# New keys' probabilities of a batch's two heads laid side by side, with one transpose for both

## The chip, the cores and the metric

The kernel runs on one core of one Trainium2 chip. The metric is the device time of one execution in microseconds (us). A profile of one execution gives the start and the length of every instruction on TensorE (PE), VectorE (DVE), ScalarE (ACT), GpSimd (POOL) and the queue of SyncE (SP).

## The reference

The input x is (64, 32, 512): 64 batches of 32 tokens. The kernel adds a paged attention layer and then a small per-session convolution layer. Nearly all the work is in the attention:

```python
q = rope(rmsnorm(x @ Wq.T)); k = rope(rmsnorm(x @ Wk.T)); v = x @ Wv.T      # 32 query heads, 8 key heads, D = 128
k_all = concat([k_cache[block_table], k]);  v_all = concat([v_cache[block_table], v])   # 512 cached + 32 new keys
scores = where(valid, q @ k_all.T / sqrt(D), -1e30)
o = softmax(scores) @ v_all
x = x + o @ Wo.T
```

A key head serves 4 query heads. "New keys" are the 32 keys of the batch's own tokens. They stand beside the 512 cached keys (`L`), which makes 544 (`KEYS`).

## The kernel before

The work is cut into 64 tiles: 4 pairs of key heads (`p`) times 16 groups of 4 batches (`t`), so a tile holds 4 x 32 = 128 tokens. A tile has 8 units (`u`, 0 to 7): unit u is batch u // 2 of the tile and head u % 2 (`hk`) of the pair. A unit's rows are 4 query heads x 32 tokens = 128 partitions, its columns the 544 keys. Even units are the first head of a batch, odd units the second.

A unit goes through these steps, each line of the profile with the function that it stands in:

- `scores` (L1247 by the helper `product`): 6 matmuls into the two banks pS. There is one pS, so the scores of u + 1 wait for `masked` of u (v_max). The first scores of units 0 and 1 also wait for the tile's turned queries (v_qtl).
- `masked` (L959, DVE): adds the mask, scales, keeps the row's extreme in BIAS, and writes PB, which has two halves, one for even and one for odd units.
- `exp` (L762, ACT), in place in PB, then `norm` (DVE): the reciprocal (L972) and the multiplication (L974).
- `pt` (PE): 4 transposes of 128 x 128 for the cached keys into bank pPT (L1320), and one for the 32 new keys into bank pPN (L1321). It is issued one unit late, so pt(u - 1) stands right behind scores(u).
- ACT's `pt` (L746) copies pPT to PTS, and DVE's `pn` (L985) copies pPN to PN at the partitions of the batch, b * 32 and up.
- `pv` (L1339 for the cached keys, 8 instructions; L1340 for the new ones, 2), two units late, into pO. It waits for the DVE step `otl` of the unit before it.
- ACT's `oth` and DVE's `otl` (L942, OTL<-pO) take pO away as a high and a low part.

Between these steps PE has, in every unit, 6 or 8 matmuls of 512 columns (L1247 into pF) for the projections of the next tile (`PROJ`) or the output product of the tile before (`OUTP`), and in units 5, 6 and 0 the transposes of queries and keys into pQ (`qt`, L1292). DVE has the squares, the normalisation (L1003), the rotation (L1013), the low parts `qtl` (L942, QTL<-pQ) and one addition to ACC a tile (`add`, L1040). POOL has the powers, the rotation sums and the gathers of cached values. SP and ACT issue the loads of cached keys.

Each engine's order is written out by hand, in its function `tile`, as a loop over u. On PE a unit is: scores(u), pt(u - 1), qt(T, 2) in unit 0, projections or output product, qt of the next tile, pv(u - 2). On DVE a unit is: masked(u), otl(u - 3), pn(u - 1), in odd units the next batch's `mask` (L946), norm(u), and then the rest: in unit 0 qtl(T, 2) and add, in unit 6 L1003, L1013 and qtl. The weights are exchanged in four tiles around each change of pair (the last two tiles of a pair and the first two of the next), with more work on ACT, DVE and POOL. The last tile has no next tile to project.

Of the kernel before, what the change touches and what calls it, by code (L numbers as in the profile page):

```python
# [15 lines left out]
L = NPP * PSIZE  # L16
# [10 lines left out]
WC = QC + KC + VC  # L27
SLOTS_K = NPP + 1
CHUNK = 8
CHUNKS = PAGES // CHUNK  # L30
# [33 lines left out]
def cond_resid_kernel(nc, x, xT, wqkv, wo, norm_w, kT, vc, pages, table, lens, lens_b, sess_c, sess_b, chan, seq,  # L64
                      w_sess, b_sess, w2, b2, cst, out):
    ctx = ExitStack()
    with ctx:
# [10 lines left out]
        XH, XL = sb("XH", [P, CH, P], F32R), sb("XL", [P, CH, P], F32R)  # L78
        KK = sb("KK", [P, BT, SLOTS_K, 2, 2, S], F32R)
        VV = sb("VV", [P, BT, BLK, VC])  # L80
# [3 lines left out]
        PLACE = sb("PLACE", [B, NP * NPP], I32)  # L84
        PB = sb("PB", [P, 2, KEYS])
        PB4 = PB[:, :, 0:L].rearrange("p i (n k) -> p i k n", k=BLK)
        PTS = sb("PTS", [P, 2, BLK, P])
# [11 lines left out]
        QN, U, V = QU[:, 0:QC + KC], QU[:, QC + KC:2 * (QC + KC)], QU[:, 2 * (QC + KC):]  # L99
        MASK = sb("MASK", [P, 2, KEYS])  # L100
        ACC = sb("ACC", [P, HID])
# [14 lines left out]

        ANG = PB[:, :, :].rearrange("p i k -> p (i k)")[:, 0:NT * HALF]
        TURNS = PN[:, :, :].rearrange("p u k -> p (u k)")
        SIN = MASK[:, :, :].rearrange("p i k -> p (i k)")[:, 0:NT * HALF]
        TABS = VV[:, 2:4, :, :].rearrange("p b (t h) c -> p b t (h c)", h=2).rearrange("p b t (c d) -> p b t c d", d=D)  # L120
# [12 lines left out]
        Z = VF[:, 3072:4096].rearrange("p (i n) -> p i n", i=2)  # L133
        Y = PB[:, :, :].rearrange("p i k -> p (i k)")[:, 0:1024].rearrange("p (i n) -> p i n", i=2)
        HB = [a.rearrange("p (h n) -> p h n", h=2)
# [84 lines left out]
        def done(T, u):  # L220

            return T * UN + (u + 1)

        def third(j):
# [122 lines left out]
        def load_k(e, p, t, b, lo, hi):  # L347


            row = bass.at_runtime_partition(PLACE[0:1, bass.ds(p * NPP + lo, hi - lo)], t * BT + b)  # L350
            _, places = nc.values_load_multi_w_load_instructions(
                row, engines=(e.engine,), min_val=0, max_val=(NP * PAGES - 1) * PAGE_BYTES,
                skip_runtime_bounds_check_because="the DMA itself checks its address against kd")
            for i, at in enumerate(places):
                e.dma_start(KK[:, b, lo + i, :, :, :].rearrange("p h l k -> p (h l k)").bitcast(U8),  # L355
                            kd_bytes[bass.ds(at, PAGE_BYTES)].rearrange("(d n) -> d n", d=P)).then_inc(d_k[b], 16)
# [256 lines left out]
        def _(pool):  # L613
# [14 lines left out]
            def new_keys(T, b, start=False):  # L628

                if b == 0:  # L630

                    pool.wait_ge(v_qtl, T * 3 + 1)
                if not start:

                    pool.wait_ge(t_s, done(T - 1, 2 * b + 1))

                pool.sem_inc(g_step, 1)
                nc.gpsimd.tensor_copy(KK[:, b, NPP, :, :, :],
                                      KN[:, :, :, b * S:(b + 1) * S].rearrange("p l h s -> p h l s")).then_inc(g_new, 1)
# [104 lines left out]
        def _(act):  # L744
# [14 lines left out]
            def exp(T, u):  # L759

                act.wait_ge(v_max, done(T, u))
                nc.scalar.activation(PB[:, u % 2, :], PB[:, u % 2, :], ACT.Exp, bias=BIAS[:, u:u + 1], scale=-1.0,  # L762
                                     accum_out=RSUM[:, u:u + 1]).then_inc(a_exp, 1)
# [67 lines left out]
            for k in (4, 5):  # L831
                first_wh(k)
            act.wait_ge(v_angle, 1)
            nc.scalar.activation(SIN, ANG, ACT.Sin).then_inc(a_sin, 1)
            act.wait_ge(v_angle, 2)
            nc.scalar.activation(TURNS, TURNS, ACT.Sin).then_inc(a_sin, 1)
# [94 lines left out]
        def _(dve):  # L931
# [12 lines left out]
            def mask(T, t, b):  # L944

                nc.vector.tensor_scalar(MASK[:, b % 2, 0:L], RAMP[:, :], LENB[:, bass.ds(t * BT + b, 1)], 0.0,  # L946
                                        ALU.add, ALU.min).then_inc(v_mask, 1)
# [5 lines left out]
            def masked(T, u):  # L953

                dve.wait_ge(t_s, done(T, u))
                dve.wait_ge(v_mask, T * BT + (u // 2 + 1))

                dve.sem_inc(v_step, 1)
                nc.vector.tensor_tensor_reduce(out=PB[:, u % 2, :], in0=pSC, in1=MASK[:, u // 2 % 2, :], scale=-SCALE, scalar=3e38, op0=ALU.add, op1=ALU.min,  # L959
                                               accum_out=BIAS[:, u:u + 1]).then_inc(v_max, 1)  # L960
# [8 lines left out]
            def norm(T, u):  # L969

                dve.wait_ge(a_exp, done(T, u))
                nc.vector.reciprocal(RS[:, u:u + 1], RSUM[:, u:u + 1]).then_inc(v_rs, 1)  # L972
                dve.wait_ge(v_rs, done(T, u))
                nc.vector.tensor_scalar(PB[:, u % 2, :], PB[:, u % 2, :], RS[:, u:u + 1], None, ALU.mult).then_inc(v_norm, 1)  # L974

# [4 lines left out]
            def pn(T, u):  # L980

                dve.wait_ge(t_pt, done(T, u))
                u %= UN
                b = u // 2
                nc.vector.tensor_copy(PN[b * S:(b + 1) * S, u, :], pPN[0:S, 0:P]).then_inc(v_pn, 1)  # L985

# [127 lines left out]
            link(nc.vector.memset(PN[:, :, :], 0.0))  # L1114
            link(nc.vector.memset(MASK[:, :, L:KEYS], 0.0))
            mask(0, 0, 0)
# [3 lines left out]
            def tile(p, T, t, par, ahead, nxt, c):  # L1120
                first = known(T) == 0
                for u in range(UN):
                    masked(T, u)
                    if not (first and u < 3):
                        otl(T, u - 3, par)
                    if not (first and u < 1):
                        pn(T, u - 1)
                    if u % 2:
                        if ahead or u < UN - 1:
                            mask(T, t, u // 2 + 1)  # L1130
                        elif nxt:
                            mask(T + 1, 0, 0)
                    norm(T, u)
                    if u == 0 and not first:
# [44 lines left out]
            def after(T):  # L1179
                otl(T, -3, 0)  # L1180
                pn(T, -1)
                otl(T, -2, 0)
# [53 lines left out]
        def _(pe):  # L1236
# [58 lines left out]
            def scores(T, u, par):  # L1295
# [10 lines left out]
                for lo, hi in ((0, EDGE), (EDGE, SLOTS_K)):  # L1306
                    kh, kl = (KK[:, b, lo:hi, hk, i, :] for i in range(2))
                    dst = pSC[:, lo * S:hi * S].rearrange("p (n s) -> p n s", s=S)
# [3 lines left out]
            def pt(T, u, wait_bank):  # L1312

                pe.wait_ge(v_norm, done(T, u))
                if wait_bank:

                    pe.wait_ge(a_pt, done(T, u - 1))
                    pe.wait_ge(v_pn, done(T, u - 1))
                for k in range(BLK):
                    turn(pPT[:, k * P:(k + 1) * P], PB4[:, u % 2, k, :], IDENT[:, :])  # L1320
                turn(pPN[0:S, 0:P], PB[:, u % 2, L:KEYS], IDENT[:, :]).then_inc(t_pt, 1)  # L1321

            def pv(T, u, par, wait_bank=True, wait_p=False):

                if wait_p:

# [11 lines left out]
                for k in range(BLK):  # L1338
                    mm(pO[:, 0:P], VV[:, b, k, hk * D:(hk + 1) * D], PTS[:, u % 2, k, :], start=(k == 0), stop=False)  # L1339
                mm(pO[:, 0:P], VN[:, par, hk * D:(hk + 1) * D], PN[:, u, :], start=False, stop=True).then_inc(t_pv, 1)  # L1340

# [163 lines left out]
```

## Time and profile before

| what | value |
|---|---|
| median of 3 runs | 2395.96 us (2394.3 to 2399.76) |
| profiled execution, its own time | 2397.58 us |
| its span in the profile | 2395.8 us |
| mean granted TensorE clock | 0.987 |
| PE matmul busy | 96% of the span |
| DVE busy | 76% |
| ACT, POOL busy | 48%, 47% |
| chain of work that ended last | PE 85%, DVE 7% |

How to read it: the busy share of PE counts matmuls whose ends are modelled, so it says that PE is rarely empty, not that it works at its peak. The chain of work that ended last goes back from the last instruction, at each step to what released it. Its pieces on PE are counted from the end of one group of matmuls to the end of the next, which makes their lengths the cost in PE's own stream. In the timeline an instruction's length also has its pipeline in it, so neighbours overlap.

### The profile page before, as it was taken

To read this page: it belongs to the slowest core of one execution; us is meant where nothing else is said; L and a number is where in the kernel's file an instruction comes from. 1 tells how busy PE (TensorE), PEld (TensorE's weight loads), DVE (VectorE), ACT (ScalarE), POOL (GpSimd) and SP (SyncE) were. 2 spreads that over 40 slices of the span, in tenths; PEclk is the share of its full clock that TensorE was granted. 3 is DMA by queue.
4 is the path that set the end of the run, shared out by engine and by line. 5 is a ranking of instruction groups with operands and counts; after the bars stand their busy time and mean duration, and the time that the engine had idled before them with its cause. 6 is when DMAs were issued, how large, how long until landed. Compare 5 with 4: busy or idle time off the path is not lost.

```text
span 2395.8 us, 59098 instructions
## 1 busy us (share of the span) xinstructions
PE 2289.9 (96%) x15361; PEld 2065.5 (86%) x15361; DVE 1822.5 (76%) x5844; ACT 1140.0 (48%) x2725; POOL 1127.6 (47%) x1344
## 2 busy tenths in 40 slices
PE   3599999999999999999999999999999999999996
PEld 2489999999889999999898999999898999999981
DVE  7577877777887787777778777777788777777767
ACT  3254444445554444444554444444555444444445
POOL 6244544454554454445555445444545544544450
PEclk7799999999999999999999999999999999999999
DMA  8887777778887877877888777777787777776753
GB/s 252 276 238 227 222 221 228 216 221 242 239 254 221 235 216 217 229 221 225 250 234 246 226 228 219 216 230 223 232 249 236 220 214 212 208 210 203 223 163 128
DMA packets 723457, 537.31 MB, mean 224 GB/s; under 512 B 78752, under 2 KB 638128, under 8 KB 723248
## 3 DMA queue, kind: packets, MB, share of 16 engines
q1 hardware_dynamic: 538224, 330.11, 46.8%
q0 software_dynamic: 37408, 134.78, 19.0%
q10 hardware_dynamic: 147680, 70.84, 10.5%
q8 instruction: 48, 0.79, 0.1%
q14 instruction: 97, 0.79, 0.1%
HBM read 492.43 MB, written 47.19 MB: 225 GB/s over the span
## 4 chain that ended last, share of the span: by engine, by line
PE 85%; DVE 7%; SPq 2%; ACT 2%; issue 2%; DMA 1%; ACTq 1%; POOL 0%; DVEq 0%; POOLq 0%
PE pF L1247 34%; PE pO L1339 18%; PE pS L1247 15%; PE pPT L1320 9%; PE pO L1340 4%; PE pQ L1292 3%; PE pPN L1321 2%; SPq L355 1%; DVE PB L959 1%; ACT PB L762 1%; ACTq L355 1%; DVE QU L993 0%; DMA TAB<-tabd 0%; DVE PB L1068 0%; DVE PB L974 0%
## 5 line engine op out<-in xcount | busy, mean ns | idle before, releaser
L762 ACT ACTIVATE PB<-PB,BIAS 128x544 f32<-128x544 f32 x512 | 384.4, 751 | 680.4 <-DVE BIAS L959 680.0
L959 DVE CUSTOM_DVE_ANT_0 PB<-pS,MASK 128x544 f32<-128x544 f32 x512 | 369.9, 722 | 340.2 <-PE pS L1247 337.5
L1339 PEld LDWEIGHTS pO<-PTS,VV 128*128 128x128 f32 x4096 | 526.3, 192 | 60.6 <-DVE OTL L942 27.8
L1339 PE MATMUL pO<-PTS,VV 128*128 128x128 f32 x4096 | 543.3, 276 | 21.2 <-DVE OTL L942 20.5
L624 POOL DMA_INDIRECT VV<-in_vc,IDXC x256 | 269.9, 1054 | 565.8 <-PE pO L1340 368.8
L1247 PE MATMUL pS<-KK,QTH 128*128 128x288 f32 (+1 forms) x2048 | 456.1, 312 | 1.4 <-DVE QTL L942 0.9
L645 POOL TENSOR_TENSOR RSTD<-RV,EXPO 128x4 f32<-128x4 f32 (+1 forms) x192 | 185.3, 965 | 488.3 <-DVE RV L997 488.3
L1247 PE MATMUL pF<-WH,XH 128*128 128x512 f32 x768 | 316.2, 412 | 46.1 <-DVE WL L942 29.4
L1320 PE MATMUL pPT<-IDENT,PB 128*128 128x128 f32 x2048 | 333.8, 286 | 2.5 <-DVE PB L974 2.3
L1247 PEld LDWEIGHTS pS<-KK,QTH 128*128 128x128 f32 x2048 | 321.5, 191 | 2.3 <-issue 2.0
L1247 PE MATMUL pF<-WH,XL 128*128 128x512 f32 x768 | 315.5, 411 | 0.0
L1247 PE MATMUL pF<-WL,XH 128*128 128x512 f32 x768 | 309.3, 403 | 0.0
L974 DVE TENSOR_SCALAR PB<-PB,RS 128x544 f32<-128x544 f32 x512 | 285.3, 557 | 18.1
L1247 PE MATMUL pS<-KK,QTL 128*128 128x288 f32 (+1 forms) x1024 | 297.8, 291 | 0.0
L746 ACT ACTIVATE PTS<-pPT 128x512 f32<-128x512 f32 x512 | 296.5, 579 | 0.3 <-PE pPN L1321 0.3
L657 POOL TENSOR_TENSOR QU<-QU,TAB 128x512 f32<-128x512 f32 (+1 forms) x192 | 254.8, 1327 | 80.8 <-DVE QU L1003 72.1
L1320 PEld LDWEIGHTS pPT<-IDENT,PB 128*128 128x128 f32 x2048 | 287.9, 209 | 4.0 <-DVE PB L974 3.9
L746 ACT ACTIVATE OTH<-pO 128x128 fp32r<-128x128 f32 x512 | 140.8, 275 | 235.9 <-PE pO L1340 221.5
L1247 PE MATMUL pF<-WOH,OTH 128*128 128x512 f32 x512 | 213.6, 417 | 0.7 <-DVE OTL L942 0.7
L1247 PEld LDWEIGHTS pF<-WH,XH 128*128 128x128 f32 x768 | 146.5, 191 | 70.9 <-DVE XL L942 17.7
L1247 PE MATMUL pF<-WOL,OTH 128*128 128x512 f32 x512 | 207.5, 405 | 0.0
L1247 PE MATMUL pF<-WOH,OTL 128*128 128x512 f32 x512 | 202.7, 396 | 0.0
(110 smaller groups left out, 3877.3 us busy)
## 6 DMA issues: line engine op xcount, KB each, us to landing
KK<-kd SPq DMA_DIRECT2D x3088, 64.0 KB
KK<-kd ACTq DMA_DIRECT2D x1008, 64.0 KB
ACC<-accd SPq DMA_DIRECT2D x64, 256.0 KB
accd<-ACC SPq DMA_DIRECT2D x64, 256.0 KB
XR<-in_xT SPq DMA_DIRECT2D x63, 256.0 KB
TAB<-tabd SPq DMA_DIRECT2D x63, 256.0 KB
kd<-KOUT SPq DMA_DIRECT2D x26, 512.0 KB, 4.4
STAGE<-in_wqkv SPq DMA_DIRECT2D x13, 512.0 KB
```

The lines of the kernel that those rows point to most:

```text
L624: nc.gpsimd.indirect_dma_start(out=VV[:, b, :, :].rearrange("p k c -> p (k c)"), out_offset=None, in_=vc, in_offset=bass.IndirectOffsetOnA ...
L645: nc.gpsimd.tensor_tensor(RSTD[:, h0:h0 + n], RV[:, h0:h0 + n], EXPO[:, 0:n], ALU.pow).then_inc(g_rstd, 1)
L657: nc.gpsimd.tensor_tensor(u, by_head(QN[:, cols], n), c, ALU.mult).then_inc(g_u, 1)
L746: return nc.scalar.activation(dst, src, ACT.Copy, **kw)
L762: nc.scalar.activation(PB[:, u % 2, :], PB[:, u % 2, :], ACT.Exp, bias=BIAS[:, u:u + 1], scale=-1.0, accum_out=RSUM[:, u:u + 1]).then_inc( ...
L959: nc.vector.tensor_tensor_reduce(out=PB[:, u % 2, :], in0=pSC, in1=MASK[:, u // 2 % 2, :], scale=-SCALE, scalar=3e38, op0=ALU.add, op1=ALU ...
L974: nc.vector.tensor_scalar(PB[:, u % 2, :], PB[:, u % 2, :], RS[:, u:u + 1], None, ALU.mult).then_inc(v_norm, 1)
L1247: last = mm(dst, a, b, start=(i == 0), stop=(i == total - 1))
L1292: last = turn(pQ[:, h * P:(h + 1) * P], U[:, (h0 + h) * D:(h0 + h + 1) * D], IDENT[:, :])
L1320: turn(pPT[:, k * P:(k + 1) * P], PB4[:, u % 2, k, :], IDENT[:, :])
L1339: mm(pO[:, 0:P], VV[:, b, k, hk * D:(hk + 1) * D], PTS[:, u % 2, k, :], start=(k == 0), stop=False)
L1340: mm(pO[:, 0:P], VN[:, par, hk * D:(hk + 1) * D], PN[:, u, :], start=False, stop=True).then_inc(t_pv, 1)
```

## The change

For even units PB now holds the 32 new keys first and the 512 cached ones behind them; for odd units it is the other way round. The odd unit's half of PB stands in front, so the new keys of both heads of a batch are 64 neighbouring columns. One transpose, issued with the odd unit, turns both into partitions 0 to 63 of pPN: the odd unit's at 0 to 31, the even unit's at 32 to 63. pt of an even unit has 4 transposes, that of an odd unit 5.

The even unit's mask result overwrites columns that this transpose reads, so masked(u) of an even u waits for pt(u - 1). DVE's copy is pn(u - 2) in every unit in place of pn(u - 1). PE's pv waits for it ahead of its last matmul. In odd units DVE does norm(u) ahead of the mask of the next batch. There is one mask with 32 zeros on each side in place of two. In KK a batch has 18 places: the first head's new keys are at the front, the second head's at the end. At the start the sine is written over the angles, and ACT does it after both angle tensors are made.

```diff
@@ layouts
+PLACES_K = NPP + 2
-        KK = sb("KK", [P, BT, SLOTS_K, 2, 2, S], F32R)
+        KK = sb("KK", [P, BT, PLACES_K, 2, 2, S], F32R)
-        PB = sb("PB", [P, 2, KEYS])
-        PB4 = PB[:, :, 0:L].rearrange("p i (n k) -> p i k n", k=BLK)
+        PB = sb("PB", [P, 2 * KEYS])
-        MASK = sb("MASK", [P, 2, KEYS])
+        MASK = sb("MASK", [P, S + KEYS])
-        SIN = MASK[:, :, :].rearrange("p i k -> p (i k)")[:, 0:NT * HALF]
+        SIN = ANG
+        def probs(u):
+            return PB[:, KEYS:2 * KEYS] if u % 2 == 0 else PB[:, 0:KEYS]
+
+        def cached(u, k):
+
+            base = KEYS + S if u % 2 == 0 else 0
+            return PB[:, base:base + L].rearrange("p (n k) -> p k n", k=BLK)[:, k, :]
@@ load_k (SyncE and ScalarE queues), new_keys (GpSimd)
-                e.dma_start(KK[:, b, lo + i, :, :, :].rearrange("p h l k -> p (h l k)").bitcast(U8),
+                e.dma_start(KK[:, b, 1 + lo + i, :, :, :].rearrange("p h l k -> p (h l k)").bitcast(U8),
-                nc.gpsimd.tensor_copy(KK[:, b, NPP, :, :, :],
+                ends = KK[:, b, :, :, :, :].rearrange("p n h l s -> p (n h) (l s)")[:, 0:2 * PLACES_K:2 * PLACES_K - 1, :]
+                nc.gpsimd.tensor_copy(ends.rearrange("p h (l s) -> p h l s", l=2),
                                       KN[:, :, :, b * S:(b + 1) * S].rearrange("p l h s -> p h l s")).then_inc(g_new, 1)
@@ ScalarE: exp works on probs(u); at the start
-            act.wait_ge(v_angle, 1)
+            act.wait_ge(v_angle, 2)
             nc.scalar.activation(SIN, ANG, ACT.Sin).then_inc(a_sin, 1)
-            act.wait_ge(v_angle, 2)
             nc.scalar.activation(TURNS, TURNS, ACT.Sin).then_inc(a_sin, 1)
@@ VectorE: mask, masked, norm, pn
-                nc.vector.tensor_scalar(MASK[:, b % 2, 0:L], RAMP[:, :], LENB[:, bass.ds(t * BT + b, 1)], 0.0,
+                nc.vector.tensor_scalar(MASK[:, S:S + L], RAMP[:, :], LENB[:, bass.ds(t * BT + b, 1)], 0.0,
                 dve.wait_ge(t_s, done(T, u))
+                if u % 2 == 0 and not (known(T) == 0 and u == 0):
+
+
+                    dve.wait_ge(t_pt, done(T, u - 1))
                 dve.wait_ge(v_mask, T * BT + (u // 2 + 1))
-                nc.vector.tensor_tensor_reduce(out=PB[:, u % 2, :], in0=pSC, in1=MASK[:, u // 2 % 2, :], scale=-SCALE, scalar=3e38, op0=ALU.add, op1=ALU.min,
+                nc.vector.tensor_tensor_reduce(out=probs(u), in0=pSC,
+                                               in1=MASK[:, (0 if u % 2 == 0 else S):][:, 0:KEYS], scale=-SCALE, scalar=3e38, op0=ALU.add, op1=ALU.min,
                                                accum_out=BIAS[:, u:u + 1]).then_inc(v_max, 1)
-                dve.wait_ge(t_pt, done(T, u))
+                hk = u % 2
+                dve.wait_ge(t_pt, done(T, u + 1 - hk))
                 u %= UN
                 b = u // 2
-                nc.vector.tensor_copy(PN[b * S:(b + 1) * S, u, :], pPN[0:S, 0:P]).then_inc(v_pn, 1)
+                nc.vector.tensor_copy(PN[b * S:(b + 1) * S, u, :], pPN[(1 - hk) * S:(2 - hk) * S, 0:P]).then_inc(v_pn, 1)
@@ VectorE: order of a unit
-                    if not (first and u < 1):
-                        pn(T, u - 1)
+                    if not (first and u < 2):
+                        pn(T, u - 2)
+                    norm(T, u)
                     if u % 2:
                         if ahead or u < UN - 1:
                             mask(T, t, u // 2 + 1)
                         elif nxt:
                             mask(T + 1, 0, 0)
-                    norm(T, u)
@@ TensorE: scores, pt, pv
-                    kh, kl = (KK[:, b, lo:hi, hk, i, :] for i in range(2))
+                    kh, kl = (KK[:, b, lo + hk:hi + hk, hk, i, :] for i in range(2))
-                    pe.wait_ge(v_pn, done(T, u - 1))
+                    if u % 2:
+                        pe.wait_ge(v_pn, done(T, u - 2))
                 for k in range(BLK):
-                    turn(pPT[:, k * P:(k + 1) * P], PB4[:, u % 2, k, :], IDENT[:, :])
-                turn(pPN[0:S, 0:P], PB[:, u % 2, L:KEYS], IDENT[:, :]).then_inc(t_pt, 1)
+                    last = turn(pPT[:, k * P:(k + 1) * P], cached(u, k), IDENT[:, :])
+                if u % 2:
+
+
+                    last = turn(pPN[0:2 * S, 0:P], PB[:, L:L + 2 * S], IDENT[:, :])
+                last.then_inc(t_pt, 1)
+                if not wait_p:
+
+                    pe.wait_ge(v_pn, turned)
                 mm(pO[:, 0:P], VN[:, par, hk * D:(hk + 1) * D], PN[:, u, :], start=False, stop=True).then_inc(t_pv, 1)
```

## Rows read from the trace of the kernel before

**Rows 1.** The page, part 1: engine, busy us, share of the span, instructions

```profile
PE 2289.9 (96%) x15361; PEld 2065.5 (86%) x15361; DVE 1822.5 (76%) x5844; ACT 1140.0 (48%) x2725; POOL 1127.6 (47%) x1344
```

**Rows 2.** Chain that ended last, 1000 to 1040 us: start, us, what

```profile
1025.74 0.11 PE pPN L1321
...
1032.69 0.76 PE pS L1247 x6
...
1033.94 0.11 PE pPN L1321
...
1038.22 0.49 PE pPT L1320 x4
```

**Rows 3.** Groups by line, engine PE: busy us, mean ns | idle before

```profile
L1321 PE MATMUL pPN<-IDENT,PB 128*32 128x128 f32 x512 | 139.7, 273 | 0.0
```

**Rows 4.** Timeline of DVE, units 6, 7, 0, 1: start us, us, instruction

```profile
1025.75 0.71 DVE L959 CUSTOM_DVE_ANT_0 PB<-pS,MASK 128x544 f32<-128x544 f32 x1
...
1029.36 0.69 DVE L942 TENSOR_TENSOR QTL<-pQ,QTH 128x512 fp32r<-128x512 f32 x1
1029.97 0.71 DVE L959 CUSTOM_DVE_ANT_0 PB<-pS,MASK 128x544 f32<-128x544 f32 x1
...
1030.61 0.29 DVE L942 TENSOR_TENSOR OTL<-pO,OTH 128x128 fp32r<-128x128 f32 x1
...
1033.75 0.72 DVE L959 CUSTOM_DVE_ANT_0 PB<-pS,MASK 128x544 f32<-128x544 f32 x1 [0.44 <-PE pS L1247]
...
1035.60 0.50 DVE L974 TENSOR_SCALAR PB<-PB,RS 128x544 f32<-128x544 f32 x1
1036.02 0.68 DVE L942 TENSOR_TENSOR QTL<-pQ,QTH 128x512 fp32r<-128x512 f32 x1
...
1038.44 0.72 DVE L959 CUSTOM_DVE_ANT_0 PB<-pS,MASK 128x544 f32<-128x544 f32 x1 [1.14 <-PE pS L1247]
```

**Rows 5.** Timeline of PE, first score matmul of unit 1

```profile
1037.20 0.52 PE L1247 MATMUL pS<-KK,QTH 128*128 128x288 f32 x2
```

**Rows 6.** Chain that ended last, 2296 to 2342 us, where PE waited for DVE

```profile
2301.82 0.68 DVE QTL L942
...
2305.09 0.21 DVE OTL L942
...
2305.35 1.16 PE pO L1339 x8
...
2306.73 0.78 PE pS L1247 x6
```

**Rows 7.** Timeline of PE there, the matmul that waited for QTL

```profile
2302.64 0.50 PE L1247 MATMUL pS<-KK,QTH 128*128 128x288 f32 x2 [0.89 <-DVE QTL L942]
```

**Rows 8.** Timeline of DVE: copy to partitions 0 to 31, copy to 32 to 63

```profile
1004.43 0.27 DVE L985 COPY PN<-pPN 32x128 f32<-32x128 f32 x1
1004.63 0.47 DVE L946 TENSOR_SCALAR MASK<-RAMP,LENB 128x512 f32<-128x512 f32 x1
...
1013.20 0.28 DVE L985 COPY PN<-pPN 32x128 f32<-32x128 f32 x1
1013.51 0.49 DVE L946 TENSOR_SCALAR MASK<-RAMP,LENB 128x512 f32<-128x512 f32 x1
```

**Rows 9.** Waits of DVE: us in total, times, longest

```profile
DVE RS L972 <- ACT PB L762: 109.5, 258, 0.9
```

**Rows 10.** Timeline of DVE, the output sum at the start of tiles 14, 15, 17, 18

```profile
577.84 0.68 DVE L1040 TENSOR_TENSOR ACC<-pF,ACC 128x512 f32<-128x512 f32 x1
...
616.53 0.68 DVE L1040 TENSOR_TENSOR ACC<-pF,ACC 128x512 f32<-128x512 f32 x1
...
686.19 0.68 DVE L1040 TENSOR_TENSOR ACC<-pF,ACC 128x512 f32<-128x512 f32 x1
...
722.85 0.68 DVE L1040 TENSOR_TENSOR ACC<-pF,ACC 128x512 f32<-128x512 f32 x1
```

**Rows 11.** Chain that ended last in tile 14

```profile
592.72 0.73 DVE PB L959
```

More of the change, by code:

```diff
@@ L115, in cond_resid_kernel @@
         IDXW = sb("IDXW", [P, NT], U32)
-        ANG = PB[:, :, :].rearrange("p i k -> p (i k)")[:, 0:NT * HALF]
+        ANG = PB[:, 0:NT * HALF]
         TURNS = PN[:, :, :].rearrange("p u k -> p (u k)")
-        SIN = MASK[:, :, :].rearrange("p i k -> p (i k)")[:, 0:NT * HALF]
+        SIN = ANG
         TABS = VV[:, 2:4, :, :].rearrange("p b (t h) c -> p b t (h c)", h=2).rearrange("p b t (c d) -> p b t c d", d=D)
@@ L133, in cond_resid_kernel @@
         Z = VF[:, 3072:4096].rearrange("p (i n) -> p i n", i=2)
-        Y = PB[:, :, :].rearrange("p i k -> p (i k)")[:, 0:1024].rearrange("p (i n) -> p i n", i=2)
+        Y = PB[:, 0:1024].rearrange("p (i n) -> p i n", i=2)
         HB = [a.rearrange("p (h n) -> p h n", h=2)
@@ L761, in exp @@
                 act.wait_ge(v_max, done(T, u))
-                nc.scalar.activation(PB[:, u % 2, :], PB[:, u % 2, :], ACT.Exp, bias=BIAS[:, u:u + 1], scale=-1.0,
+                nc.scalar.activation(probs(u), probs(u), ACT.Exp, bias=BIAS[:, u:u + 1], scale=-1.0,
                                      accum_out=RSUM[:, u:u + 1]).then_inc(a_exp, 1)
@@ L973, in norm @@
                 dve.wait_ge(v_rs, done(T, u))
-                nc.vector.tensor_scalar(PB[:, u % 2, :], PB[:, u % 2, :], RS[:, u:u + 1], None, ALU.mult).then_inc(v_norm, 1)
+                nc.vector.tensor_scalar(probs(u), probs(u), RS[:, u:u + 1], None, ALU.mult).then_inc(v_norm, 1)
             def kl(c):
@@ L1114, in _ @@
             link(nc.vector.memset(PN[:, :, :], 0.0))
-            link(nc.vector.memset(MASK[:, :, L:KEYS], 0.0))
+            link(nc.vector.memset(MASK[:, 0:S], 0.0))
+            link(nc.vector.memset(MASK[:, S + L:S + KEYS], 0.0))
             mask(0, 0, 0)
@@ L1180, in after @@
                 otl(T, -3, 0)
+                pn(T, -2)
                 pn(T, -1)
@@ L1317, in pt @@
                     pe.wait_ge(a_pt, done(T, u - 1))
-                    pe.wait_ge(v_pn, done(T, u - 1))
+                    if u % 2:
+                        pe.wait_ge(v_pn, done(T, u - 2))
                 for k in range(BLK):
-                    turn(pPT[:, k * P:(k + 1) * P], PB4[:, u % 2, k, :], IDENT[:, :])
-                turn(pPN[0:S, 0:P], PB[:, u % 2, L:KEYS], IDENT[:, :]).then_inc(t_pt, 1)
+                    last = turn(pPT[:, k * P:(k + 1) * P], cached(u, k), IDENT[:, :])
+                if u % 2:
+                    last = turn(pPN[0:2 * S, 0:P], PB[:, L:L + 2 * S], IDENT[:, :])
+                last.then_inc(t_pt, 1)
             def pv(T, u, par, wait_bank=True, wait_p=False):
+                turned = done(T, u)
                 if wait_p:
```

## The prediction

> **What bounds the kernel now.** I read the page first: PE is busy for 96% of the span, DVE for 76% [rows 1]. Whether PE is really the bound is told by the chain that ended last. Between 1000 and 1040 us it is PE alone, piece behind piece without a gap, and its pieces give the price of each group in PE's own stream [rows 2]. Third, DVE's sum into ACC, once a tile, is a clock for the tiles: 34.83 us on average in tiles 15 and 16, but 38.69 and 36.66 us in tiles 14 and 17, around the change of pair [rows 10]. So a tile costs what PE costs, except where the weights change, where DVE and ACT set the pace. The last question is how much room DVE leaves. Its timeline shows the start of each masked [rows 4], and the last tile, where PE has little work, shows what a PE that waits for DVE looks like [rows 6, 7].
>
> **What is removed.** Today every unit has a transpose into pPN, 512 in all [rows 3]; half of them go, four in each of 64 tiles, from pt of units 0, 2, 4 and 6. In the chain one costs 0.11 us [rows 2]. A tile gains 4 x 0.11 = 0.44 us, all of it on the path. The remaining one has 64 columns of weights in place of 32. Four transposes with 128 cost 0.49 us [rows 2], 0.12 each, so width costs at most 0.01 us, and I leave it out. The row of the group gives 273 ns as the mean length of one [rows 3], but that has the pipeline in it; that price is a rival below. The Trainium skill, "TensorE: Matmul & The Clock Gate", Part 4 (PE-mode transpose), gives about 275 ns for a 128 x 128 transpose in one kernel's context. The trace agrees as to length, and its chain says that the next one starts long before; by the page's figure as a price the 256 would bring 70 us instead of 28.
>
> **What is added: masked of even units waits for pt(u - 1).** PE issues that right behind scores(u). In unit 0 the scores end at 1033.45 (1032.69 + 0.76) and the transposes at 1034.05 (1033.94 + 0.11) [rows 2]. DVE starts masked 0.30 us after the scores' end there (1033.75), and 0.22 us in unit 1 (1038.22 to 1038.44) [rows 2, 4]. I take 0.26 for the new wait as well, with both as ends. In units 2 and 4 PE has 8 long matmuls between pt and pv, and DVE had idle time; otl then still comes ahead of pv, so I cost them nothing. If that cover goes, it is as in the last tile. Two places have a chain without slack.
>
> *Unit 0, turned queries.* masked(0) would start at 1034.31, 0.56 us later. exp, the reciprocal, norm and QTL follow it in series, so QTL ends at 1036.70 + 0.56 = 1037.26 [rows 4]. Then comes a second cost. A copy into PN that goes to partitions 32 to 63 lets the next instruction, the mask, start 0.31 us after the copy's start; one that goes to partitions 0 to 31 lets it start after 0.20 us [rows 8]. So going back to another group of partitions holds the next instruction for about 0.1 us. After the change the copy in even units reads pPN at partitions 32 to 63, and the next DVE instruction that reads a bank is QTL, at partition 0, which now overlaps norm by 0.08 us [rows 4]. The trace has no such case on the reading side; I bound it by 0 and 0.11 and take 0.10, since the writing side shows it: 1037.36. A waiting PE starts 0.14 us after QTL's end (2302.50 to 2302.64) [rows 6, 7]: 1037.50, against 1037.20 today [rows 5]. Stall 0.30 us, ends 0.16 and 0.34.
>
> The Trainium skill, "VectorE: DVE Perf Modes", section on two Vector instructions with no wait between them, says that an instruction is held until all earlier ones are finished when its input starts in another quadrant of partitions than the last one read from the same memory. By that rule the 0.10 us is there; without it the sum below would be 9 us less.
>
> *Units 6 and 7, the low part ahead of pv.* The transposes in unit 6 end at 1025.85 [rows 2], so masked(6) starts at 1026.11 instead of 1025.75, 0.36 us later. DVE then works in series through norm, L1003, L1013 and QTL to masked(7), which follows QTL without a gap (1029.36 + 0.69 against 1029.97) [rows 4]. The hold on QTL adds 0 to 0.10; I take 0.07. The OTL behind masked(7) ends at 1030.90 + 0.43 = 1031.33 [rows 4]. A PE that waited for OTL has pv done 1.43 us after OTL's end (2305.30 to 2306.73) [rows 6]: 1032.76. Today it is 1032.69 [rows 2], and without the transpose of pt(6) it would be 1032.58. Stall 0.18 us, ends 0.07 and 0.25.
>
> *The other new wait,* v_pn ahead of pv's last matmul: the copy follows OTL at once, and pv's first 8 instructions take 0.9 us or more, so they hide it. The shift of pn from u - 1 to u - 2 costs nothing for the same reason. The mask behind norm in odd units makes DVE idle while exp runs, as in the even units now: 258 waits of together 109.5 us [rows 9], 0.4 us each. In units 1, 5 and 7 idle time takes that up. In unit 3 DVE would be done just as the later masked(4) may start, so I take 0, and keep 0.4 us as the end for a rival.
>
> *Moved only:* the cached keys' DMAs and POOL's copy of the new keys have other addresses and the same number, size, queue and waits; the two sines at the start run while DVE still splits weights. Nothing each.
>
> **The sum.** A normal tile: -0.44 + 0.30 + 0.18 = +0.04 us, ends -0.21 and +0.15. 55 tiles are normal (2 to 62 less six around the three changes of pair): +2 us, ends -12 and +8. In tile 14 the chain passes through masked of unit 4 at 592.72 [rows 11] and then through DVE and ACT in series; it starts about 0.5 us later, and the mask, no longer hidden behind exp, adds 0.4 us. Tile 17 takes the 0.5 us alone. Three changes of pair: +4 us, ends 0 and +7. In the last tile PE waits for OTL in nearly every unit [rows 6], so units 0, 2 and 4 cost 0.56 us each, less 0.44: +1 us. Tiles 0 and 1 wait for transfers: 0. Together +7 us, ends -11 and +16. The profiled execution took 2397.58 us, which makes 2404.6. It was 1.6 us above the median of the runs shown, so against the median of 2395.96 I say 2403.
>
> **The rivals.** My own case, two new stalls a tile that eat the transposes: 0.42, at 2403.
>
> *No hold on QTL* (0.27). The stalls are 0.20 and 0.11, a tile gains 0.13 us, 7 us in all, less the 5 of the other tiles: 2394, no change. For it: no row shows the hold on the reading side. Against it: the writing side does.
>
> *The waits fit* (0.12). DVE has 24% idle, and if masked's delay were absorbed in front of both waits, 55 x 0.44 = 24 us come, less 5: 2377. Against it: both chains are in series in the rows.
>
> *DVE becomes the bound, clearly slower* (0.15). Its place is masked(6) behind unit 5, and masked(4) behind unit 3: norm ahead of the mask adds 0.4 us to DVE's work there. If this exceeds the 0.4 to 0.6 us by which masked is late anyway, the rest comes on top in unit 7. At 0.3 us a tile that is 16 us more: 2419. It decides once the stalls of a tile pass 0.5 us.
>
> *A transpose costs PE its full length* (0.02). 4 x 0.27 = 1.09 us a tile [rows 3]: -1.09 + 0.48 makes -0.61, 55 times -34, and 5: 2367. The chain speaks against it [rows 2]. The page on TensorE named above gives this figure.
>
> That the change doesn't do what it says (a pair's transpose dearer than 0.12 us) is bounded by the width above and is in the rest, 0.02.
>
> **Numbers.** The likeliest case gives 2403. The range of 2383 to 2415 has my case, the one without the hold, and half of the DVE case; it leaves out 0.2. My own case alone goes from 2394 to 2412. A measurement of this kernel can tell 0.2%, 4.8 us, from no change: 2391.2 to 2400.8. My case is slower in 6 of 10 and else no change, the one without hold is no change in 7 of 10 and else faster. So slower 0.42, same 0.36, faster 0.22.
>
> **What would show it.** L1321 with 256 instructions and 64 columns; the tile clock at 34.85 to 35.0 us; PE waiting for QTL in unit 0 and for OTL in unit 7, 0.2 to 0.3 us each; masked of even units released by PE's pPN and 0.6 us behind the scores; QTL in unit 0 starting behind norm's end instead of 0.08 us ahead of it. A tile clock of 34.4 would prove me wrong about both stalls, one of 35.2 or more would put the bound on DVE.

## The result and the profile after

The changed kernel takes 2423.1 us (median; 2422.12 to 2427.01) beside 2395.52 us for the kernel before on the same chip: ratio 1.0112, 95% interval 1.01 to 1.0124. It is 27.6 us slower. Its profiled execution took 2422.14 us with a span of 2420.3 us, at a granted clock of 0.987 as before. So the two profiled executions stand 24.6 us apart.

PE does less and DVE does no more, as a view of the page shows: parts 1 and 4, to be held against [rows 1].

```profile
PE 2288.7 (95%) x15105; PEld 2044.6 (84%) x15105; DVE 1816.2 (75%) x5845; ACT 1127.7 (47%) x2725; POOL 1124.3 (46%) x1344
...
PE 57%; DVE 19%; issue 11%; ACTq 5%; ACT 4%; SPq 2%; DVEq 1%; DMA 1%; POOL 0%; POOLq 0%
```

256 instructions of PE are gone. But the chain that ended last was 85% PE and 7% DVE, and is now 57% PE and 19% DVE, with 11% "issue": time in which an engine waited for nothing that the profile shows. The bound has gone from one engine's throughput to a ring of several engines' answers. Busy shares say nothing of that: DVE's share even fell.

The group of the paired transpose, by line (busy us, mean ns | idle before), answers to [rows 3]:

```profile
L1345 PE MATMUL pPN<-IDENT,PB 128*64 128x128 f32 x256 | 69.8, 273 | 0.0
```

Half the instructions, twice the columns, the same mean length: the doubled width cost nothing.

The clock of the tiles, DVE's sum into ACC in the timeline of DVE, answers to [rows 10]:

```profile
1012.62 0.68 DVE L1058 TENSOR_TENSOR ACC<-pF,ACC 128x512 f32<-128x512 f32 x1
...
1048.12 0.68 DVE L1058 TENSOR_TENSOR ACC<-pF,ACC 128x512 f32<-128x512 f32 x1
...
1083.25 0.68 DVE L1058 TENSOR_TENSOR ACC<-pF,ACC 128x512 f32<-128x512 f32 x1
```

Two kinds of tile: 35.50 us and 35.13 us, against 34.86 before. The longer kind are mostly the tiles in which DVE also splits a chunk of keys for the next pair (its low part, KOUT; 25 such instructions in the run). Laid out over the whole run, from the 64 starts of this sum in both kernels:

| part of the run | forecast, us | measured, us |
|---|---|---|
| up to the first sum | 0 | +0.9 |
| normal tiles | +2 (55 tiles) | +19.0 (48 tiles: 29 by 0.27, 19 by 0.59) |
| around the three changes of pair | +4 | +4.4 (12 tiles) |
| last tile | +1 | +1.0 |
| the rest | 0 | -0.7 |

So the term that was wrong is that of a normal tile. (The forecast's normal tiles count all but the two around each change; the measured ones leave out four there and tile 62.) Where in a tile? The timeline of PE, the first matmul of scores of units 6, 7, 0 and 1, with pO and the paired transpose between, answers to [rows 5]:

```profile
1003.58 0.51 PE L1267 MATMUL pS<-KK,QTH 128*128 128x288 f32 x2
...
1006.52 1.16 PE L1365 MATMUL pO<-PTS,VV 128*128 128x128 f32 x8
...
1007.66 0.52 PE L1267 MATMUL pS<-KK,QTH 128*128 128x288 f32 x2
...
1008.99 0.27 PE L1345 MATMUL pPN<-IDENT,PB 128*64 128x128 f32 x1
...
1012.85 0.38 PE L1267 MATMUL pS<-KK,QTH 128*128 128x288 f32 x1 [0.19 <-DVE QTL L953]
```

From unit 7's scores to the next tile's first it is 4.08 us, against 3.88 before; from unit 0 to unit 1 it is 5.19 against 4.75. Units 1, 3 and 5 became 0.11 to 0.14 us shorter each (at the median unit 1 is 4.20 against 4.33). That is all of the change: 3 x 0.12 gained, 0.20 and 0.44 lost, +0.28 us.

The timeline of DVE there, masked of unit 6, of unit 7 with the OTL behind it, masked, norm and QTL of unit 0, answers to [rows 4]:

```profile
1001.23 0.72 DVE L974 CUSTOM_DVE_ANT_0 PB<-pS,MASK 128x544 f32<-128x544 f32 x1 [0.52 <-PE pPN L1345]
...
1005.54 0.71 DVE L974 CUSTOM_DVE_ANT_0 PB<-pS,MASK 128x544 f32<-128x544 f32 x1
...
1006.18 0.29 DVE L953 TENSOR_TENSOR OTL<-pO,OTH 128x128 fp32r<-128x128 f32 x1
...
1009.64 0.72 DVE L974 CUSTOM_DVE_ANT_0 PB<-pS,MASK 128x544 f32<-128x544 f32 x1 [0.73 <-issue]
...
1011.48 0.50 DVE L990 TENSOR_SCALAR PB<-PB,RS 128x544 f32<-128x544 f32 x1
1012.01 0.69 DVE L953 TENSOR_TENSOR QTL<-pQ,QTH 128x512 fp32r<-128x512 f32 x1
```

Follow unit 0. The paired transpose ends at 1009.26 (1008.99 + 0.27) and masked starts at 1009.64, 0.38 later, where I had taken 0.26. QTL starts at 1012.01, behind norm's end at 1011.98 and not ahead of it: 2.37 us after masked, where it was 2.27. QTL ends at 1012.70 and PE starts 0.15 later. Unit 7's pO starts at 1006.52, as soon as OTL is done (1006.47), and is now the stretched form of 1.16 us that [rows 6] showed for a waiting PE.

Why 0.38? The chain that ended last shows the queue of DVE in that gap (start, us, what; DVEq is a wait or register instruction that it works off):

```profile
1009.31 0.02 DVEq L970
...
1009.38 0.05 DVEq L971
...
1009.49 0.02 DVEq L973
1009.51 0.13 issue
1009.64 0.12 DVE PB L974
```

L970 is the new wait. L971 and L973, at the lines of the wait for the mask and of the step count, stand behind it. They are worked off only once L970 has been, and masked starts 0.26 us after L971. But these two stand ahead of masked in the kernel before as well, in even units. What is new in the answer is one entry more in the queue, 0.07 us from L970 to L971.

Here is the answer of DVE over the normal tiles: from the end of the last matmul or transpose that it waits for to the start of masked, as medians of the units in which DVE was idle for over 0.1 us. The runs b_wait and a_onewait are described below; the first adds the new wait to the kernel before, the second takes the other one out of the changed kernel.

| kernel | even units, us | odd units, us |
|---|---|---|
| before | 0.28 to 0.30 | 0.22 |
| after, b_wait | 0.36 to 0.37 | 0.22 to 0.23 |
| a_onewait | 0.28 to 0.30 | 0.22 |

So the 0.26 of the forecast was 0.10 to 0.12 too small for two reasons: it is the mean of an even unit (0.30) and an odd one (0.22), while only even units have the new wait, and it has no price for the entry itself (0.07).

### The profile page after: what moved, and what is told of

Its sections match the earlier page's. It is cut to its first block, busy times and chain, and to the rows that moved or that the text cites. A ratio compares the mean times of both kernels' runs of the same rounds, so it can differ in the third digit from the quotient of the medians.

```text
span 2420.3 us, 58794 instructions
## 1 busy us (share of the span) xinstructions
PE 2288.7 (95%) x15105; PEld 2044.6 (84%) x15105; DVE 1816.2 (75%) x5845; ACT 1127.7 (47%) x2725; POOL 1124.3 (46%) x1344
## 4 chain that ended last, share of the span: by engine, by line
PE 57%; DVE 19%; issue 11%; ACTq 5%; ACT 4%; SPq 2%; DVEq 1%; DMA 1%; POOL 0%; POOLq 0%
PE pF L1267 22%; PE pO L1365 12%; PE pS L1267 12%; PE pPT L1341 7%; DVE PB L974 4%; ACTq L362 3%; PE pO L1369 3%; DVE QTL L953 2%; ACTq L366 2%; ACT PB L774 2%; DVE QU L1011 2%; DVE MASK L957 2%; DVE QU L1021 1%; SPq L366 1%; DVE RS L988 1%
## 5 line engine op out<-in xcount | busy, mean ns | idle before, releaser
L1365 PE MATMUL pO<-PTS,VV 128*128 128x128 f32 x4096 | 549.3, 277 | 32.5 <-DVE OTL L953 30.2
L635 POOL DMA_INDIRECT VV<-in_vc,IDXC x256 | 264.3, 1032 | 561.0 <-PE pO L1369 379.3
L669 POOL TENSOR_TENSOR QU<-QU,TAB 128x512 f32<-128x512 f32 (+1 forms) x192 | 263.0, 1370 | 91.2 <-DVE QU L1021 85.1
L990 DVE TENSOR_SCALAR PB<-PB,RS 128x544 f32<-128x544 f32 x512 | 290.7, 568 | 17.9
L988 DVE RECIPROCAL RS<-RSUM 128x1 f32<-128x1 f32 x512 | 84.1, 164 | 205.2 <-ACT PB L774 203.9
```

What stands on the lines that cost most here:

```text
L635: nc.gpsimd.indirect_dma_start(out=VV[:, b, :, :].rearrange("p k c -> p (k c)"), out_offset=None, in_=vc, in_offset=bass.IndirectOffsetOnA ...
L669: nc.gpsimd.tensor_tensor(u, by_head(QN[:, cols], n), c, ALU.mult).then_inc(g_u, 1)
L990: nc.vector.tensor_scalar(probs(u), probs(u), RS[:, u:u + 1], None, ALU.mult).then_inc(v_norm, 1)
```

## The experiments

In batches on one chip each; the median of the kernel before was 2398.34 us in the first four, 2396.88 in the next four, 2398.99 in the last four. Ratios are to it, with 95% intervals; "tile" is the clock of a normal tile.

| label | median us | ratio | tile, us |
|---|---|---|---|
| b_wait | 2426.11 | 1.0124 [1.0107, 1.0141] | 35.28 |
| b_less | 2373.32 | 0.9903 [0.9887, 0.992] | 34.41 |
| b_swap | 2399.72 | 1.0008 [0.9999, 1.0018] | 34.86 |
| a_onewait | 2416.09 | 1.0082 [1.0065, 1.0098] | 35.01, 35.06 |
| a_u0 | 2399.58 | 1.0009 [1.0, 1.0018] | 34.68, 34.95 |
| a_u7 | 2531.04 | 1.0554 [1.0538, 1.057] | |
| a_both | 2510.85 | 1.0477 [1.0463, 1.0491] | |
| a_reset | 2409.66 | 1.0048 [1.0032, 1.0063] | 34.96, 35.06 |
| a_u7b | 2404.07 | 1.0022 [1.0013, 1.0031] | 34.83, 35.06 |
| a_both2 | 2380.5 | 0.9925 [0.9912, 0.9939] | 34.41, 34.64 |
| a_all2 | 2379.24 | 0.9919 [0.9906, 0.9933] | 34.41, 34.56 |
| b_moves | 2397.24 | 0.9992 [0.9983, 1.0002] | 34.86 |

Where two clocks stand, the second is that of tiles with a chunk of keys. In b_wait nine other tiles take 35.60, mostly with a unit 0 of 5.35 us. Besides the two misses told below, the medians of b_wait, b_less, a_reset, a_u7b and a_both2 lie 1 to 4 us outside the ranges that were expected.

**b_wait: the new wait alone, in the kernel before.**

```diff
                 dve.wait_ge(t_s, done(T, u))
+                if u % 2 == 0 and not (known(T) == 0 and u == 0):
+                    dve.wait_ge(t_pt, done(T, u - 1))
```

> The kernel before with one thing added: masked of an even unit also waits for the transposes of the unit before. Nothing is removed. Theory A (the wait is the cost: in units 0 and 7 DVE's chain is in series with PE, and DVE answers 0.36 us after the last transpose, as in the changed kernel's trace): stalls of 0.3 us in unit 0 and 0.1 us in unit 7, a tile of 35.25 us, 2417 to 2424 us. Theory B (the later copies and the order of DVE cost most): the wait alone brings less than 0.15 us a tile, under 2405 us.

The timeline of PE in b_wait, scores of units 7, 0 and 1, and that of DVE, masked, norm and QTL of unit 0:

```profile
1003.44 0.51 PE L1249 MATMUL pS<-KK,QTH 128*128 128x288 f32 x2
...
1007.43 0.52 PE L1249 MATMUL pS<-KK,QTH 128*128 128x288 f32 x2
...
1012.50 0.51 PE L1249 MATMUL pS<-KK,QTH 128*128 128x288 f32 x2
```

```profile
1009.42 0.72 DVE L961 CUSTOM_DVE_ANT_0 PB<-pS,MASK 128x544 f32<-128x544 f32 x1 [0.76 <-issue]
...
1011.26 0.50 DVE L976 TENSOR_SCALAR PB<-PB,RS 128x544 f32<-128x544 f32 x1
1011.68 0.68 DVE L942 TENSOR_TENSOR QTL<-pQ,QTH 128x512 fp32r<-128x512 f32 x1
```

Unit 7 is 3.99 us (+0.11), unit 0 is 5.07 (+0.32), and no other unit changed. The wait alone costs as much as the whole change. QTL starts 2.26 us after masked, 0.08 ahead of norm's end: here the copies come from partitions 0 to 31, and nothing holds it.

**b_less: the gain alone.** The kernel before without the transpose of the new keys in even units, so the output leaves those keys out.

```diff
-                turn(pPN[0:S, 0:P], PB[:, u % 2, L:KEYS], IDENT[:, :]).then_inc(t_pt, 1)
+                if u % 2 or known(T) == 0:
+                    last = turn(pPN[0:S, 0:P], PB[:, u % 2, L:KEYS], IDENT[:, :])
+                last.then_inc(t_pt, 1)
```

> The kernel before without the transpose of the new keys in even units (left out: even units' copies into PN repeat the odd unit's values, from the second tile on). No wait is added. If PE's own stream is the bound and one transpose costs 0.11 to 0.12 us in it: a tile of 34.38 us, 2366 to 2370 us. If a transpose can cost PE its full length of 0.27 us: 2330. If PE is not the bound: over 2385.

It gained 25.0 us, 34.41 a tile: 0.45 for four transposes, 0.11 each, which is what the chain of before gave and not the 273 ns of the group's mean.

**b_swap: norm ahead of the mask, in the kernel before.**

```diff
+                    norm(T, u)
                     if u % 2:
...
-                    norm(T, u)
```

> The kernel before with norm ahead of the next batch's mask in odd units, nothing else. Theory A (a normal tile has room for it, the tiles with a chunk of keys to split have not): 2395 to 2401 us. Theory B (this order is a main part of the loss, through units 3 and 5): over 2405 us.

No difference: alone, the order has slack in the normal tiles, but for two with a chunk of keys, which took 35.06 us.

**a_onewait: one wait in place of two.** In even units t_pt of unit u - 1 implies the scores of u, since PE issues it behind them.

```diff
-                dve.wait_ge(t_s, done(T, u))
                 if u % 2 == 0 and not (known(T) == 0 and u == 0):
                     dve.wait_ge(t_pt, done(T, u - 1))
+                else:
+                    dve.wait_ge(t_s, done(T, u))
```

> The changed kernel with one DVE wait less in even units: t_pt of the unit before already implies the scores, so the wait for t_s goes. If the 0.36 us between the last transpose and masked (0.26 was forecast) hold a second wait that is worked off only after the first is met, masked comes up to 0.1 us earlier in units 6 and 0: 5 to 12 us less, 2411 to 2418. If the answer time is the semaphore's own: 2423.

**a_reset: the hold taken away.** A copy of one column from partitions 0 to 31 of pPN behind each copy from 32 to 63.

```diff
...
+                if not hk:
+                    last = nc.vector.tensor_copy(RESET[0:S, 0:1], pPN[0:S, 0:1])
+                last.then_inc(v_pn, 1)
```

> The changed kernel with a copy of one column from partitions 0 to 31 of pPN behind each copy that reads partitions 32 to 63, while DVE waits for exp anyway. If going back to partition 0 holds QTL until norm is finished (0.1 us in units 0 and 6), this takes the hold out of the chain: 0.1 us or somewhat more a tile less, 2411 to 2417. If there is no such hold: 2423.

The timeline of DVE, masked, norm and QTL of unit 0, first in a_onewait, then in a_reset:

```profile
1003.63 0.72 DVE L973 CUSTOM_DVE_ANT_0 PB<-pS,MASK 128x544 f32<-128x544 f32 x1 [0.66 <-issue]
...
1005.47 0.50 DVE L989 TENSOR_SCALAR PB<-PB,RS 128x544 f32<-128x544 f32 x1
...
1006.00 0.69 DVE L953 TENSOR_TENSOR QTL<-pQ,QTH 128x512 fp32r<-128x512 f32 x1
```

```profile
1003.88 0.72 DVE L975 CUSTOM_DVE_ANT_0 PB<-pS,MASK 128x544 f32<-128x544 f32 x1 [0.70 <-PE pPN L1349]
...
1005.15 0.15 DVE L1006 COPY RESET<-pPN 32x1 f32<-32x1 f32 x1
...
1005.72 0.50 DVE L991 TENSOR_SCALAR PB<-PB,RS 128x544 f32<-128x544 f32 x1
1006.14 0.68 DVE L954 TENSOR_TENSOR QTL<-pQ,QTH 128x512 fp32r<-128x512 f32 x1
```

In a_onewait the transposes ended at 1003.32 (3.05 + 0.27) and masked began 0.31 later: the spare wait was worth 0.07 us there, and QTL is still held (2.37 after masked, behind norm's end). In a_reset masked's answer is still 0.37, but QTL comes 2.26 after masked, ahead of norm's end. One more instruction on DVE in every even unit made the kernel 0.64% faster (1.0112 to 1.0048): the two experiments separate the terms, and both are real.

**a_u0 and a_u7b: each stall taken away by itself.** a_u0 puts unit 0's turned queries ahead of exp on ACT and ahead of norm on DVE; a_u7b puts the turned queries of unit 6 into unit 7, ahead of its norm.

```diff
@@ a_u0, ACT
-                    exp(T, u)
                     if u == 0 and not first:
                         qth(T, 2, par)
+                    exp(T, u)
@@ a_u0, DVE
+                    if u == 0 and not first:
+                        qtl(T, 2, par)
                     norm(T, u)
...
-                    if u == 0 and not first:
-                        qtl(T, 2, par)
@@ a_u7b, DVE
+                    if u == 7 and (ahead or nxt):
+                        qtl(T + 1, 1, 1 - par)
                     norm(T, u)
...
-                        for j in thirds("turn", u):
-                            qtl(T + 1, j, 1 - par)
+                        if u == 5:
+                            qtl(T + 1, 0, 1 - par)
```

> The changed kernel, and in unit 0 the turned queries go ahead: ScalarE copies them before exp, DVE takes their low part before norm. Theory A (0.44 us a tile of the loss is PE waiting for QTL in unit 0): 62 tiles times 0.44 = 27 us less, 2396, a tile of 34.7 us. Rival (the stall would only move to another wait of unit 0): over 2410.

> The changed kernel with DVE's QTL of unit 6 moved to unit 7, this time ahead of norm, so that it ends some 2.3 us behind the scores of unit 7; the scores of the next unit 0 begin 2.8 us behind them. In the run that had it behind norm and mask PE waited 1.9 us for it. Theory A (unit 7's stall is 0.32 us a tile, 0.68 in tiles that split a chunk of keys): 24 to 27 us less than 2423, 2396 to 2400. Rival (any move of this QTL costs more than it gives): over 2410.

The timeline of PE, the first scores of units 0 and 1 in a_u0, then of units 7, 0 and 1 in a_u7b:

```profile
997.00 0.52 PE L1267 MATMUL pS<-KK,QTH 128*128 128x288 f32 x2
...
1001.75 0.51 PE L1267 MATMUL pS<-KK,QTH 128*128 128x288 f32 x2
```

```profile
996.76 0.51 PE L1269 MATMUL pS<-KK,QTH 128*128 128x288 f32 x2
...
1000.53 0.52 PE L1269 MATMUL pS<-KK,QTH 128*128 128x288 f32 x2
...
1005.73 0.51 PE L1269 MATMUL pS<-KK,QTH 128*128 128x288 f32 x2 [0.20 <-DVE QTL L953]
```

a_u0: unit 0 is back at 4.75. a_u7b: unit 7 is 3.77 and unit 0 still 5.20. A normal tile without a chunk got 0.45 and 0.30 us shorter, and a tile with a chunk about 0.5 and 0.4. So the stalls sit where the rows put them. a_u7b gave 19 us and not the 24 to 27 expected: in tiles with a chunk 0.4 us came back and not 0.68.

**a_u7 and a_both: two misses.** Here QTL of unit 6 went behind unit 7's norm and mask, in a_both together with a_u0's move.

```diff
-                        for j in thirds("turn", u):
+                        for j in {5: [0], 7: [1]}.get(u, []):
                             qtl(T + 1, j, 1 - par)
```

> The changed kernel with DVE's QTL of unit 6 moved to unit 7 behind norm and mask; PE and ScalarE keep their order. Theory A (0.32 us a tile, and 0.68 in tiles that split a chunk of keys, is PE waiting for OTL in unit 7): 24 to 27 us less, 2396 to 2399. Rival (pushed work makes masked of unit 0 late): over 2410.

> The changed kernel with both moves. If the two stalls are all that the changed kernel lost, PE's stream is the bound again and is 4 transposes a tile shorter than before: a tile of 34.4 us, 2367 to 2373 us, below both kernels. Rival (DVE has become the bound): over 2390.

Unit 7 is the short one: without projections or output product, the next scores come 3.8 us behind its own, and QTL was not done by then. The timeline of PE in a_both has the wait, and the table by stretch (us, PE busy (x), granted clock, DMA share, GB/s) what followed:

```profile
1525.35 0.53 PE L1267 MATMUL pS<-KK,QTH 128*128 128x288 f32 x2 [1.86 <-DVE QTL L953]
```

```profile
1521.00:1525.00 4.00, 2.49 (x16) 1.00 0.94 299
1525.00:1530.00 5.00, 4.65 (x21) 0.66 0.83 236
```

```profile
1526.38 0.83 PE pPT L1341 x4
...
1528.28 2.55 PE pF L1267 x8
```

The last fence is the chain that ended last: four transposes took 0.83 us and eight matmuls 2.55, where at full clock they take 0.49 and 1.83 to 1.85. I had placed QTL by how late its reader was before, and not by how soon the reader comes in that unit.

**a_both2 and a_all2: both stalls removed.** a_both2 is a_u0 with a_u7b; a_all2 has a_onewait's single wait too.

> The changed kernel with unit 0's turned queries ahead and the QTL of unit 6 ahead of norm in unit 7. If these two waits are the whole loss, a tile takes 34.38 us as in the kernel that only leaves the transposes out: 2370 to 2378 us, faster than both kernels. Rival (DVE itself is then the bound): over 2390.

> As the one before, and the needless wait for t_s in even units gone as well. If both chains already have slack, the 0.1 us earlier masked is worth nothing in normal tiles and at most 5 us around the changes of pair and in the last tile: 0 to 5 us less than the one before. If a chain is still in series with PE: 6 to 12 us less.

The timeline of PE in a_both2, first scores of units 7, 0 and 1, and the clock of a tile in the timeline of DVE:

```profile
985.61 0.51 PE L1269 MATMUL pS<-KK,QTH 128*128 128x288 f32 x2
...
989.38 0.52 PE L1269 MATMUL pS<-KK,QTH 128*128 128x288 f32 x2
...
994.14 0.51 PE L1269 MATMUL pS<-KK,QTH 128*128 128x288 f32 x2
```

```profile
1028.50 0.69 DVE L1058 TENSOR_TENSOR ACC<-pF,ACC 128x512 f32<-128x512 f32 x1
...
1062.91 0.69 DVE L1058 TENSOR_TENSOR ACC<-pF,ACC 128x512 f32<-128x512 f32 x1
```

3.77 and 4.76: both stalls are gone, and a tile without a chunk of keys takes 34.41 us, exactly that of b_less. A tile with a chunk takes 34.64. With the two moves the change is worth 0.75% (0.9925) over the kernel before. a_all2 is no different from it within the intervals: in tiles without a chunk DVE's answer is off the path, and its length is free.

**b_moves: the same two moves in the kernel before.**

> The kernel before with the same two moves of the turned queries, and nothing of the change. In it PE waits for neither, so the moves should be worth nothing by themselves: 2392 to 2399 us. If the moves help by themselves (around the changes of pair), under 2390.

Nothing (0.9992, the interval holds 1). The moves don't bring time by themselves; they give back what the new wait took. So the 0.75% is the transposes'.

## Why the prediction was wrong in size

**The price of a transpose** was right: 0.11 us (b_less), and the width free. The rival of the full length is out.

**The two places** were right, and so was what stands there: QTL in unit 0, OTL ahead of pv in unit 7 (b_wait, a_u0, a_u7b), and no stall in units 2 and 4.

**The step that failed is the size of the stalls,** and in it the term "I take 0.26 for the new wait as well": it is 0.36 to 0.38, above both of my ends (0.22 and 0.30). Up to 0.04 of the difference came from averaging in an odd unit, since even units answered in 0.28 to 0.30 all along, and 0.07 from the new wait's own entry in DVE's queue, which I had put at nothing; a_onewait takes an entry away and is back at 0.28 to 0.30. Unit 0 cost 0.44, where I gave 0.30 with an end of 0.34; unit 7 cost 0.32 against the 3.76 that it would have been without its transpose, where I gave 0.18 with an end of 0.25. Each missed by 0.14, of which 0.10 to 0.11 is this one number. Summed anew from the experiments:

| a normal tile | us |
|---|---|
| the wait alone, units 7 and 0 (b_wait) | +0.11 +0.32 |
| transposes of units 0, 2 and 4, each issued in the unit behind | -0.36 |
| that of unit 6, in unit 7 where PE waits for OTL anyway | 0 |
| what after has more than b_wait in units 7 and 0 (4.08 to 3.99, 5.19 to 5.07) | +0.09 +0.12 |
| sum, measured +0.27 | +0.28 |

**The hold on QTL** was right: 0.12 us in unit 0, and a_reset took it away (5.07 there). In unit 7 a_reset gave back 0.04 us (4.08 to 4.04, medians), where I had taken 0.07; the rest of the 0.09 in the table was not followed, and at the median of the normal tiles it is 0.07 (b_wait 4.01). The rows of QTL say it: held when the copy before it came from partitions 32 to 63 (after, a_onewait), not held when it came from 0 to 31 (b_wait, a_reset). The Trainium skill, "VectorE: DVE Perf Modes", section on two Vector instructions with no wait between them, has that rule, and the trace agrees on the reading side too. The rival without the hold is out.

**"In units 1, 5 and 7 idle time takes that up"** failed for unit 5 in tiles with a chunk of keys, 19 tiles by another 0.32 us, 6 us in all. The timeline of DVE and POOL in such a tile, units 5 to 7:

```profile
1033.11 1.08 DVE L990 TENSOR_SCALAR PB<-PB,RS 128x544 f32<-128x544 f32 x1
...
1033.16 0.73 POOL L675 TENSOR_TENSOR QU<-QU 128x256 f32<-128x256 f32 x1
...
1034.11 0.47 DVE L957 TENSOR_SCALAR MASK<-RAMP,LENB 128x512 f32<-128x512 f32 x1
...
1036.49 0.72 DVE L974 CUSTOM_DVE_ANT_0 PB<-pS,MASK 128x544 f32<-128x544 f32 x1
...
1037.80 1.05 POOL L635 DMA_INDIRECT VV<-in_vc,IDXC  x1 [0.18 <-issue]
...
1038.33 0.75 DVE L990 TENSOR_SCALAR PB<-PB,RS 128x544 f32<-128x544 f32 x1
...
1041.04 0.71 DVE L974 CUSTOM_DVE_ANT_0 PB<-pS,MASK 128x544 f32<-128x544 f32 x1
```

The mask no longer fills the time in which exp runs, so norm, mask, KOUT, the squares and KN follow in a row, and masked of unit 6 starts without idle time ahead of it, 0.11 us later than in the other tiles. In the row norm took 1.08 us in place of 0.50, beside a POOL instruction that adds in SBUF (in tiles without a chunk it is the mask that is stretched, to 0.96, and the idle time ahead of masked of unit 6 takes that up). Masked of unit 7 comes 4.55 us after that of unit 6 instead of 4.31. That is another stretch: norm of unit 6 is now late enough to run beside POOL's gather of cached values, and takes 0.75 us instead of 0.50. Before, the mask stood in that place of unit 5 and was the one to be stretched, while exp ran, as the timeline of DVE in the kernel before shows one tile earlier:

```profile
987.32 1.06 DVE L946 TENSOR_SCALAR MASK<-RAMP,LENB 128x512 f32<-128x512 f32 x1
...
988.49 0.50 DVE L974 TENSOR_SCALAR PB<-PB,RS 128x544 f32<-128x544 f32 x1
```

The half microsecond was hidden there and is in DVE's series now. That is the place of my rival "DVE becomes the bound", but only the first 0.11 us have the mechanism it named; the 0.24 of unit 6's norm no rival had. In b_wait and in b_swap alone, the tiles with a chunk take no longer than the others (but for the two of b_swap); in the changed kernel, which has both, they do. The slack is shared, and I had spent it twice. It is also a near thing: in a_onewait the surplus of such a tile is 0.05 us, in a_reset 0.10. That rival's time, 2419, was the nearest of all, but its 16 us were to come from every tile; 6 came from 19 of 48, the rest from the answer time.

**The changes of pair and the last tile** came out as summed: +4.4 for +4, +1.0 for +1. **The range** (2383 to 2415) was too low at the top: I had let the ends of both stalls add to +0.15 us a tile, but its upper bound, 0.30 for the answer, had no room for the new entry in the queue, and nothing in the sum stood for the tiles with a chunk.

**Open.** a_both2 is still 7 us behind b_less. Around the changes of pair b_less gains 5 us on the kernel before and a_both2 none, and some tiles with a chunk take 34.64. DVE and ACT in series would explain it; no run isolates it. Nor was it followed why unit 0 is 5.35 us in nine tiles of b_wait. Why the first sum comes 0.9 us later is open as well: this start lies between 158.7 and 163.5 us in the kernels here. Nor does any run isolate what POOL does to norm.

## What to carry to other kernels

A wait added to an instruction costs, besides the later event, its own turn in the queue (0.07 us here); if one semaphore implies the other, wait for that one alone. Take the answer time from rows of the same kind of unit as the one that gets the wait. Removing work from the bound engine is worth something only in stretches where it does not wait: ask for each removed instruction which event ends that stretch afterwards (unit 6's transpose was worth nothing). And where a change both delays an engine's start and takes work out of an idle gap, the slack can be spent only once; cost the two together in the fullest tile, and move what the waiting engine needs next ahead of the long step, but check when its reader comes in that very unit.

## What was not expected of the hardware

- The answer time of DVE went with the entries in its queue ahead of masked: 0.22 us with one (odd units of the kernel before), 0.28 to 0.30 with two, 0.36 to 0.38 with three, although only the first of them is still held up when the work of PE ends. One wait less made the kernel 7 us faster (2423.1 to 2416.1).
- A wait of 1.86 us on PE was followed by 5 us at a granted clock of 0.66, a mean between its levels of 1.2 and 2.4 GHz (0.5 and 1.0). a_both waited 80.2 us for QTL in 48 places and 23.7 us more in the same line for "issue"; it is 130 us behind a_both2, so some 26 us are not these waits. The lower clock is the likely reason, though no run isolates it: between 110 and 2300 us the granted clock fell to 0.5 in 13 places of a_both and in none of a_both2, so not every wait brought it. The mean clock of the run was 0.978, against 0.987.
- norm, 0.50 us alone, took 1.08 us while POOL added in SBUF; it ended 0.30 us behind POOL's addition (1033.89 and 1034.19). The Trainium skill, "SBUF — State Buffer", section "SBUF: two separate sides", describes a port pair that GpSimd and some VectorE instructions (those in a two-port mode, or with two inputs in SBUF) hold by turns, each for a whole instruction. This row fits it, and no run here isolates it.
